# Graph attention on one core: the transposes of adj moved from TensorE to VectorE, in 32x32 squares

## What was changed

VectorE transposes `adj`, and TensorE only multiplies. A load brings 512 columns of one graph in four transfers, one for each group of 32 partitions: partition 32q + r gets, from every 32-row strip of `adj`, row r of the strip and columns 128q to 128q + 127, in runs of 512 bytes (1024 before). VectorE's transpose exchanges rows and columns inside each 32x32 square, which leaves a column's number on its partition, and takes every fourth column of the 512, so that a block holds 128 columns that lie four apart. Rows 0 to 1535 go to three PSUM banks and 1536 to 2047 to SBUF, in two instructions, and the product with the maximum has the same two parts. The rows of x, bias and out are read and written in the matching order. The split form and its casts and subtractions are gone; all four chunks are multiplied in float32. VectorE makes xn; GpSimd keeps the dot products and the bias. The product of a block now stands two blocks behind in TensorE's loop, with five block buffers and three of the larger load buffers.

```diff
-AT_BANKS = 3
-BLOCK_BUFS = 4
-UNIT_COLS = 256
-UNIT_BUFS = 4
+UNIT_BUFS = 3
+BLOCK_BUFS = 5
+LAG = 2
+PS_BANKS = 3
...
+    SQUARES = N // SQ
+    PART_ROWS = [slice(0, PS_BANKS * CHUNK), slice(PS_BANKS * CHUNK, N)]
+    PARTS = len(PART_ROWS)
...
-    adj_units = adj.rearrange("b (t p) (u c) -> b u p t c", p=P, c=UNIT_COLS)
...
+    adj_by_square = adj.rearrange("b (c r) (s q j) -> b s q r c j", r=SQ, q=QUADS, j=P)
+    x_rows = x.rearrange("b (s p m) f -> b p s (m f)", p=P, m=PER_UNIT)
+    out_rows = out.rearrange("b (s p m) f -> b p s (m f)", p=P, m=PER_UNIT)
+    bias_rows = bias.rearrange("(s p m) f -> p s (m f)", p=P, m=PER_UNIT)
...
+        adj_sq = sb("adj_sq", [P, UNIT_BUFS, SQUARES, P])
+        sq_t = sb("sq_t", [P, N - PS_BANKS * CHUNK])
...
-        E_hi = sb("E_hi", [P, 2, SPLIT, CHUNK], F32R)
-        E_lo = sb("E_lo", [P, 2, SPLIT, CHUNK], F32R)
-        xn_hi = sb("xn_hi", [P, 2, F], F32R)
-        xn_lo = sb("xn_lo", [P, 2, F], F32R)
-        chunk_max = sb("chunk_max", [P, 2, CHUNKS])
-        neg_max = sb("neg_max", [P, 2, 1])
-        z_sum = sb("z_sum", [P, 2, 1])
-        z_inv = sb("z_inv", [P, 2, 1])
+        xn = sb("xn", [P, LAG + 1, F])
...
+            def load_unit(u):
+                b, s, slot = u // UNITS, u % UNITS, u % UNIT_BUFS
+                consumed = PER_UNIT * (u - UNIT_BUFS + 1)
+                wait(sp, sq_made, PARTS * consumed)
+                for q in (0, 2, 1, 3):
+                    sp.dma_start(adj_sq[quad(q), slot], adj_by_square[b, s, q]
+                                 ).then_inc(sq_landed[slot], 16)
...
-            def split(b, n, k):
-
-                pool.tensor_tensor(xn_hi[:, n % 2, :], x_in[:, parity(b), n, :],
-                                   z_inv[:, n % 2, :].broadcast_to([P, F]), ALU.mult).then_inc(xn_hi_done, 1)
-                pool.wait_ge(xn_hi_done, k + 1)
-                pool.wait_ge(xn_done, k + 1)
-                pool.tensor_tensor(xn_lo[:, n % 2, :], xn[:, n % 2, :], xn_hi[:, n % 2, :].bitcast(F32),
-                                   ALU.subtract).then_inc(xn_lo_done, 1)
-                for i in range(SPLIT):
-                    pool.wait_ge(hi_done, SPLIT * k + i + 1)
-                    c = FIRST_SPLIT + i
-                    pool.tensor_tensor(E_lo[:, n % 2, i, :], block[:, n % BLOCK_BUFS, c * CHUNK:(c + 1) * CHUNK],
-                                       E_hi[:, n % 2, i, :].bitcast(F32), ALU.subtract).then_inc(lo_done, 1)
...
+            for k in range(TOTAL):
+                b, n = k // BLOCKS, k % BLOCKS
+                if n in DOT_STEPS and b + 1 < B:
+                    pool.wait_ge(s_done, PARTS * (k + 1))
+                    dot(b + 1, DOT_STEPS.index(n))
+                if n in ADD_STEPS:
+                    pool.wait_ge(s_done, PARTS * (k + 1))
+                    add_bias(b, ADD_STEPS.index(n))
...
-                    act.activation(E, E, ACT.Exp, bias=neg_max[:, n % 2, :], scale=1.0,
-                                   accum_out=z_sum[:, n % 2, :]).then_inc(exp_done, 1)
-                    act.wait_ge(exp_done, k + 1)
-                    for i in range(SPLIT):
-                        c = FIRST_SPLIT + i
-                        act.copy(E_hi[:, n % 2, i, :], E[:, c * CHUNK:(c + 1) * CHUNK]).then_inc(hi_done, 1)
...
+            leaky(1)
+            for k in range(TOTAL):
+                b, n = k // BLOCKS, k % BLOCKS
+                act.wait_ge(max_done, k + 1)
+                E = block[:, k % BLOCK_BUFS, :]
+                act.activation(E, E, ACT.Exp, bias=neg_max[:, k % 4:k % 4 + 1], scale=1.0,
+                               accum_out=z_sum[:, k % 4:k % 4 + 1]).then_inc(exp_done, 1)
+                if n == 2 and b > 0:
+                    copy_yT(b - 1, 2)
+                    copy_yT(b - 1, 3)
+                if k + 2 < TOTAL:
+                    leaky(k + 2)
+                if n == 1 and b > 0:
+                    copy_yT(b - 1, 0)
+                    copy_yT(b - 1, 1)
...
+            def transposed(part):
+                return sq_ps[:].rearrange("p b c -> p (b c)") if part == 0 else sq_t[:]
+
+            def multiply(k, part):
+
+                dve.wait_ge(sq_made, PARTS * k + part + 1)
+                rows = block[:, k % BLOCK_BUFS, PART_ROWS[part]]
+                dve.tensor_tensor_reduce(rows, transposed(part), rows, 1.0, NEG_BIG, ALU.mult, ALU.max,
+                                         part_max[:, k % 4, part:part + 1]).then_inc(s_done, 1)
+
+            def transpose_squares(k, part):
+                u, m = k // PER_UNIT, k % PER_UNIT
+                slot = u % UNIT_BUFS
+                if m == 0 and part == 0:
+                    dve.wait_ge(sq_landed[slot], 16 * QUADS * (u // UNIT_BUFS + 1))
+                square = adj_sq[:, slot].rearrange("p c (a m) -> p m c a", m=PER_UNIT)
+                squares = slice(PART_ROWS[part].start // SQ, PART_ROWS[part].stop // SQ)
+                dve.transpose(transposed(part).rearrange("p (c a) -> p c a", a=SQ), square[:, m, squares]
+                              ).then_inc(sq_made, 1)
+
+            def normalise(k):
+                b, n = k // BLOCKS, k % BLOCKS
+                dve.wait_ge(exp_done, k + 1)
+                dve.reciprocal(z_inv[:, k % 4:k % 4 + 1], z_sum[:, k % 4:k % 4 + 1]).then_inc(inv_done, 1)
+                dve.wait_ge(inv_done, k + 1)
+                wait(dve, mm_done, CHUNKS * (k - LAG))
+                dve.tensor_scalar(xn[:, k % (LAG + 1), :], x_in[:, b % 2, n, :], z_inv[:, k % 4:k % 4 + 1], None,
+                                  ALU.mult).then_inc(xn_done, 1)
...
-                        dve.tensor_tensor_reduce(chunk, at_ps[:, at_bank[at], :], chunk, 1.0, NEG_BIG,
-                                                 ALU.mult, ALU.max, chunk_max[:, n % 2, c:c + 1]
-                                                 ).then_inc(s_done, 1)
-                        if c == 0 and not (first and n == 0):
-                            invert((n - 1) % BLOCKS, k - 1)
...
+            for k in range(TOTAL):
+                b, n = k // BLOCKS, k % BLOCKS
+                dve.wait_ge(leaky_done, k + 1)
+                multiply(k, 0)
+                if k > 0:
+                    normalise(k - 1)
+                if n in SUM_STEPS and b + 1 < B:
+                    sum_dots(b + 1, SUM_STEPS.index(n))
+                if n in RESIDUAL_STEPS and b > 0:
+                    add_residual(b - 1, RESIDUAL_STEPS.index(n), side_ps[:])
+                multiply(k, 1)
+                dve.wait_ge(s_done, PARTS * (k + 1))
+                dve.tensor_reduce(neg_max[:, k % 4:k % 4 + 1], part_max[:, k % 4, :], AX_X, ALU.max, negate=True
+                                  ).then_inc(max_done, 1)
+                if k + 1 < TOTAL:
+                    transpose_squares(k + 1, 0)
+                    transpose_squares(k + 1, 1)
+            normalise(TOTAL - 1)
...
-            def transpose_chunk(b, n, c):
-
-                m, half = n // PER_UNIT, n % PER_UNIT
-                at = n * CHUNKS + c
-                if c == 0 and half == 0:
-                    pe.wait_ge(adj_landed[m % UNIT_BUFS], 16 * (UNITS // UNIT_BUFS * b + m // UNIT_BUFS + 1))
-
-                wait(pe, s_done, AT_PER_BATCH * b + chunk_before(at) + 1)
-                for r in range(PER_CHUNK):
-                    last = pe.transpose(at_ps[:, at_bank[at], r * P:(r + 1) * P],
-                                        adj_sb[:, m % UNIT_BUFS, c * PER_CHUNK + r, half * P:(half + 1) * P],
-                                        ident[:])
-                last.then_inc(adj_transposed, 1)
...
-                pe.matmul(yT_ps[:, c, :], xn_hi[:, n % 2, :], E_hi[:, n % 2, i, :], start=(n == 0), stop=False)
-                pe.wait_ge(xn_lo_done, count + 1)
-                pe.matmul(yT_ps[:, c, :], xn_lo[:, n % 2, :], E_hi[:, n % 2, i, :], start=False, stop=False)
-                pe.wait_ge(lo_done, SPLIT * count + i + 1)
-                pe.matmul(yT_ps[:, c, :], xn_hi[:, n % 2, :], E_lo[:, n % 2, i, :], start=False,
-                          stop=(n == BLOCKS - 1)).then_inc(mm_done, 1)
...
+                pe.matmul(yT_ps[:, c, :], xn[:, k % (LAG + 1), :], block[:, k % BLOCK_BUFS, cols(c)],
+                          start=(n == 0), stop=(n == BLOCKS - 1)).then_inc(mm_done, 1)
...
+            for k in range(LAG, TOTAL + LAG):
+                for c in range(CHUNKS):
+                    multiply_chunk(k - LAG, c)
+                side(k)
```

More of the change, by code:

```diff
@@ L38, in gat_kernel @@
     CHUNKS = N // CHUNK
[L39 to L67, removed]
-    ADD_STEPS = [10, 11, 12, 13]
[L69 to L74, removed]
@@ L138, in gat_kernel @@
         bias_landed = sem("bias_landed")
[L139 to L148, removed]
+        x_landed = [sem(f"x_landed{i}") for i in range(2)]
+        sq_landed = [sem(f"sq_landed{i}") for i in range(UNIT_BUFS)]
         zeroed = sem("zeroed")
@@ L168, in gat_kernel @@
         last_copied = sem("last_copied")
```

(182 more changed lines are left out.)

233 lines of the change are left out of this document (83 added, 150 removed).

## What the kernel has to compute

```python
h = jnp.einsum('bnf,fo->bno', input, W)
f1 = h @ a1
f2 = h @ a2
e = f1 + jnp.swapaxes(f2, 1, 2)
e = jnp.where(e >= 0, e, ALPHA * e)
attention = jax.nn.softmax(adj * e, axis=1)
h_prime = jnp.einsum('bij,bjo->bio', attention, h) + bias[None, :, :]
return h_prime + input
```

## Baseline

| Before | value |
|---|---|
| median of 3 runs | 701.4 us (701.31 to 701.51) |
| the profiled execution | 702.45 us, span 700.3 us |
| TensorE matmul busy | 683.8 us (98%) |
| ScalarE busy | 610.8 us (87%) |
| GpSimd busy | 489.5 us (70%) |
| VectorE busy | 406.1 us (58%) |
| DMA | 160.20 MB, mean 229 GB/s, the queue's packets 71.4% of 16 engines' span |
| granted TensorE clock | 0.997 |
| 128 reductions of the maximum to neg_max | 19.9 us, 156 ns each |
| loads of adj | 64 of 2048.0 KB, median 9.1 us to landing |

### Profiler output for the unedited kernel

The page is one execution under the profiler, slowest core; times in us unless marked ns, Lnnn a source line. Parts: engine busy times, 40 slices in busy tenths (PEclk is TensorE's granted clock), DMA queues, the critical chain, the costliest instruction groups (busy, mean ns, idle before and its releaser), DMA issues.

```text
span 700.3 us, 10816 instructions
## 1 busy us (share of the span) xinstructions
PE 683.8 (98%) x3484; PEld 453.2 (65%) x3484; DVE 406.1 (58%) x1385; ACT 610.8 (87%) x557; POOL 489.5 (70%) x725
## 2 busy tenths in 40 slices
PE   4899999999999999999999999999999999999997
PEld 3566667666676666766666666766667666676665
DVE  5556555656565655655556665565655565655563
ACT  4899998999989999799998998889998999989983
POOL 0698757977679666896768966698657986635473
PEclk9999999999999999999999999999999999999999
DMA  8998758878587586875788675985758977657302
GB/s 273 337 336 288 242 169 272 253 238 271 168 274 250 181 301 199 271 250 176 248 259 252 210 232 189 301 276 188 246 173 268 292 226 242 195 192 243 108 0 61
DMA packets 169096, 160.20 MB, mean 229 GB/s; under 512 B 2016, under 2 KB 168144, under 8 KB 168144
## 3 DMA queue, kind: packets, MB, share of 16 engines
q1 hardware_dynamic: 169040, 159.51, 71.4%
HBM read 151.06 MB, written 8.45 MB: 228 GB/s over the span
## 4 chain that ended last, share of the span: by engine, by line
PE 97%; ACT 1%; DMA 1%; DVE 0%; SPq 0%; issue 0%; POOL 0%; POOLq 0%; DVEq 0%
PE yT_ps L514 47%; PE at_ps L500 32%; PE yT_ps L520 4%; PE yT_ps L524 4%; PE yT_ps L522 4%; PE side_ps L542 4%; ACT block L351 1%; DMA x_in<-in_x_dram 1%; PE yT_ps L558 1%; PE at_ps L542 0%; ACT block L394 0%; DVE products L444 0%; POOL xn L326 0%; PE side_ps L533 0%; DVE out_sb L419 0%
## 5 line engine op out<-in xcount | busy, mean ns | idle before, releaser
L514 PE MATMUL yT_ps<-block,xn 128*128 128x512 f32 x768 | 394.3, 596 | 3.0 <-POOL xn L326 3.0
L500 PEld LDWEIGHTS at_ps<-ident,adj_sb 128*128 128x128 f32 x2048 | 254.6, 141 | 220.4 <-issue 197.9
L465 DVE CUSTOM_DVE_ANT_0 block<-at_ps,block 128x512 f32<-128x512 f32 x512 | 339.9, 685 | 71.2 <-PE at_ps L500 59.4
L500 PE MATMUL at_ps<-ident,adj_sb 128*128 128x128 f32 x2048 | 307.8, 273 | 2.4 <-DMA adj_sb<-in_adj_dram 1.4
L351 ACT ACTIVATE block<-f_all 128x2048 f32<-128x2048 f32 x128 | 256.8, 2007 | 46.5 <-PE yT_ps L524 46.5
L394 ACT ACTIVATE block<-block,neg_max 128x2048 f32<-128x2048 f32 x128 | 254.9, 1991 | 16.6 <-DVE neg_max L476 16.6
L326 POOL TENSOR_TENSOR xn<-x_in,z_inv 128x128 f32<-128x128 f32 x128 | 51.2, 400 | 182.4 <-DVE z_inv L438 162.8
L308 POOL TENSOR_TENSOR E_lo<-block,E_hi 128x512 fp32r<-128x512 f32 x128 | 163.8, 1280 | 0.0
L514 PEld LDWEIGHTS yT_ps<-block,xn 128*128 128x128 f32 x768 | 116.7, 192 | 6.0 <-POOL xn L326 3.7
L438 DVE RECIPROCAL z_inv<-z_sum 128x1 f32<-128x1 f32 x128 | 20.9, 164 | 170.4 <-ACT block L394 170.4
L399 ACT CAST E_hi<-block 128x512 fp32r<-128x512 f32 x128 | 79.5, 621 | 4.0
(11 more groups left out here) (35 smaller groups left out, 209.2 us busy)
## 6 DMA issues: line engine op xcount, KB each, us to landing
adj_sb<-in_adj_dram SPq DMA_DIRECT2D x64, 2048.0 KB, 9.1
x_in<-in_x_dram SPq DMA_DIRECT2D x16, 512.0 KB, 5.2
f_all<-f_dram SPq DMA_DIRECT2D x7, 1024.0 KB, 4.8
out_dram<-out_sb SPq DMA_DIRECT2D x7, 1024.0 KB, 9.7
bias_sb<-in_L_gnn_bias_dram SPq DMA_DIRECT2D x2, 512.0 KB, 11.8
out_dram<-out_sb SPq DMA_DIRECT2D x4, 256.0 KB, 2.4
f_dram<-f_rows SPq DMA_DIRECT2D x7, 8.0 KB, 1.3
w_sb<-in_L_gnn_W_dram SPq DMA_DIRECT2D x1, 64.0 KB, 2.0
```

What stands on the lines that cost most here:

```text
L465: dve.tensor_tensor_reduce(chunk, at_ps[:, at_bank[at], :], chunk, 1.0, NEG_BIG, ALU.mult, ALU.max, chunk_max[:, n % 2, c:c + 1]).then_inc ...
L500: last = pe.transpose(at_ps[:, at_bank[at], r * P:(r + 1) * P], adj_sb[:, m % UNIT_BUFS, c * PER_CHUNK + r, half * P:(half + 1) * P], iden ...
L514: pe.matmul(yT_ps[:, c, :], xn[:, n % 2, :], block[:, n % BLOCK_BUFS, c * CHUNK:(c + 1) * CHUNK], start=(n == 0), stop=(n == BLOCKS - 1)). ...
```

## Expected

VectorE was to bound the kernel at 5.45 us a block: 698 us for 128 blocks, plus about 15 us before and 12 us after, made 725 us, raised to 728 for small gaps, with a range of 697 to 775.

## Measured

The kernel now needs 34.2% more time.

The changed kernel took 941.87 us, median of 4 runs (940.58 to 943.11), beside 701.45 us for the kernel before: a ratio of 1.342, with an interval of 1.340 to 1.345. The predicted 728 us was right in direction and far off in size.

A forecast was written before the change was run, and what follows sets the result against it.

The forecast's parts named there:

- at the same slope: VectorE's 2048 transposed elements a block, unpriced by any row of before, cost 2.3 us at the products' 1.04 ns an element.
- side work: On VectorE, four residual adds and two sums of a graph, near 0.65 us each, are 0.25 us a block.
- The start: Before the first block, about 15 us were added to the 698 us of 128 blocks.
- the forecast's sum: 128 VectorE blocks of 5.45 us, 698 us, plus about 15 us before and 12 us after: 725 us.
- Four float32 chunks: On TensorE, four chunks a block at 1.03 us each are 4.1 us, 526 us in all, so not binding.
- the small dependent instructions: On VectorE, the reciprocal, xn with its wait, the last product's wait and the reduction to neg_max add about 0.6 us.
- The queue's room: DMA moves the same bytes in shorter runs, was 71.4% busy, and was expected to have room.
- The rival of the forecast: Transpose at twice the rate: VectorE 4.3 us a block, ScalarE binds, about 605 us; chance of faster by over 0.2%: 0.19.

## Review

### Why the prediction was wrong

**The main cause.** The changed kernel is slower by 240 us, and most of that is because VectorE, which now sets the time, transposes at 1.9 ns an element where the forecast had 1.04. The transposes take every fourth float32 column from SBUF, 16 bytes from one element to the next. With that step the transpose of 1536 elements took 3040 ns; with neighbouring columns, nothing else changed, 1783 ns, and the kernel fell from 941.9 to 778.8 us; with every second column, 8 bytes apart, 1804 ns and 780.0 us. A plain copy with the 16-byte step into PSUM took 3037 ns, so it is not the transposing. With 29 of 32 loads of adj left out, the time was 940.7 us, so it is not the loads.

**The step that failed.** The forecast took the transposes "at the same slope" as VectorE's products, 1.04 ns an element and 2.3 us a block. The rows that gave this slope read elements side by side, and the diff shows the step: `"p c (a m) -> p m c a"` with m of 4. Instead the two transposes of a block held VectorE's queue for 3.86 us, so this term was short by 1.56 x 128 = 200 us. Whole blocks, from one first transpose to the next and without side work, took 6.73 us with the step and 5.13 us without, which gives 205 us for the step.

**The start.** About 15 us were allowed before the first block. VectorE's first transpose began at 28.9 us: the first load is 4 MB in place of 2 MB, and the first 15 us moved 186 GB/s. That is 14 us more. 725, the forecast's sum, plus 200 and 14 is 939 us; 941.9 were measured.

**What held.** The limit moved from TensorE to VectorE, as forecast (96% busy). Four float32 chunks were put at 4.1 us a block and took 4.4, with a mean granted clock of 0.858, and that hid behind VectorE. The products and the small dependent instructions were priced nearly rightly: a block without side work was to cost 5.45 - 0.25 = 5.20 us, and took 5.13 where the transposes read neighbouring columns. With those and with loads spread over all partitions the kernel took 719.3 us, close to the 725 us of the sum, though partly by errors that cancel: the first transpose started at 22.7 us and not at 15, and 128 blocks at the 5.33 us from one first transpose to the next (676.3 / 127) are 682 us and not 698. The forecast's "slower" holds there too, by 2.4%. Between the profiled spans, 717.3 and 700.3 us, the first transpose started 8.4 us later (22.7 against 14.3), from there to the start of the last transpose took 6.7 us more (678.0 against 671.3), and what followed 1.9 us more: VectorE's queue is about as long as TensorE's had been.

**The queue's room, a second step that failed.** The forecast gave DMA room because it had been 71.4% busy and the bytes stayed the same. In the changed kernel the slow transposes hid the mistake: VectorE waited for adj only once, before its first block. But each transfer lands on 32 partitions, and the full queue gave about 210 GB/s. With all transposes after the first block's left out the kernel still took 766.6 us with the queue full in nearly every slice. And with neighbouring columns, where the two transposes held VectorE's queue for 2.28 us a block, the forecast's price, the kernel took 778.8 us: 54 us over the sum and over the 775 of the range. Spreading each transfer over 128 partitions, in the same 512-byte runs, raised the full queue to 291 GB/s and took the kernel from 778.8 to 719.3 us; 1024-byte runs on 32 partitions gave 757 to 769 us only. The Trainium skill, "SBUF — State Buffer", section "Door 1: The DMA port swizzle", has 32 neighbouring partitions reach 8 of 16 ports; by its 435 GB/s for all 16 that would be an estimate of 218 GB/s. The traces agree, with 210 GB/s where the queue carried loads of adj alone.

**The rival of the forecast**, a transpose at twice the slope's rate and 605 us, did not occur in any run: the quickest transposes took 1783 ns for 1536 elements.

### What to carry to other kernels

Before pricing an instruction by elements, read the step of its innermost index in bytes: on float32 in SBUF, two elements in each 16 bytes were transposed at full rate here and one was not, so a layout that takes every fourth column makes VectorE's transposes cost 1.7 times as much. Ask also from which memory it reads: from PSUM the same step cost its copies nothing (next section). When work moves to an engine that will be the new limit, the price of its new instruction is the forecast; if no row has it, the range must span the ways in which it could differ. Look also for the limit behind: loads cut by groups of 32 partitions on one queue ran at 210 GB/s, and at 213 with runs twice as long, where the same loads over all 128 ran at 291.

### What the runs showed of the hardware

- VectorE's 32x32 transpose of float32 from SBUF costs 1783 ns for 1536 elements into PSUM and 669 ns for 512 into SBUF, 1.09 ns an element between the two, near the 1.03 of the products (1747 and 688 ns), and hardly more with an 8-byte step (1804 and 680). The Trainium skill, "Vector Engine (DVE) Microarchitecture Reference", section 3.8, has one element per cycle per lane. The runs agree in so far as a transpose without the 16-byte step costs nearly what a product costs, per element.
- With a 16-byte step they cost 3040 and 1102 ns. A copy with the same step cost 3037 ns for 1536 into PSUM, but 664 ns for 512 into SBUF. Why the last costs no more than a transpose without the step (669 ns) stays open.
- Reading PSUM with the same 16-byte step cost VectorE nothing: its two copies at the end took 693 ns for 512 elements in the changed kernel and 692 ns, side by side, in the kernel before. The changed kernel's, then that of the kernel before:

```profile
L378 DVE COPY yT_sb<-yT_ps 128x512 f32<-128x512 f32 x2 | 1.4, 693 | 3.1 <-PE yT_ps L391 3.1
```

```profile
L485 DVE COPY yT_sb<-yT_ps 128x512 f32<-128x512 f32 x2 | 1.4, 692 | 3.4 <-PE yT_ps L514 3.4
```

- ScalarE was slower with the step in a write to SBUF. Its four copies that spread PSUM into f1_all with 16 bytes between elements took 1128 ns each, where the same copies with contiguous elements took 585 ns in the kernel before; its copies that read PSUM with that step took 575 ns. The changed kernel's writes, then those of the kernel before:

```profile
L280 ACT COPY f_all<-yT_ps 128x512 f32<-128x512 f32 x4 | 3.9, 1128 | 4.5 <-PE yT_ps L420 4.5
```

```profile
L361 ACT COPY f_all<-yT_ps 128x512 f32<-128x512 f32 x4 | 2.3, 585 | 4.8 <-PE yT_ps L558 4.8
```

- Four transfers a unit, issued in an order that alternates between the lower and the upper 64 partitions, still gave 210 GB/s in a full queue, and 205 to 210 over the span of the runs that it bound. The same bytes in transfers over 128 partitions gave 291 GB/s in a full queue.
